# Attention on one core: turned maxima put in the bank of a narrow chunk, causal mask added in halves of 64 rows

**Profiler page.** How to read it: one execution, slowest core, us unless ns; L and a number is a source line. 1 busy time by engine, 2 the same in 40 slices (tenths; PEclk the granted TensorE clock), 3 DMA queues, 4 the chain that set the end, 5 groups by cost and what they waited for, 6 DMA issues and landing times. The chain is left out here.

```text
span 880.7 us, 16804 instructions
## 1 busy us (share of the span) xinstructions
PE 691.7 (79%) x6365; PEld 342.2 (39%) x6399; DVE 588.4 (67%) x1133; ACT 431.2 (49%) x934; POOL 240.1 (27%) x327
## 2 busy tenths in 40 slices
PE   3857999778295579999999999999988863549991
PEld 2425579777251112222223222323334431126761
DVE  5595844333566988889889888788865328863432
ACT  2341415444162048789788888877766630001220
POOL 2472346777367600000000000000101000034742
PEclk9885899999797569899999999999999965668996
DMA  5001506555336900300000000001000104001404
GB/s 184 1 12 41 163 25 168 156 153 143 111 108 118 124 12 2 101 3 5 3 5 17 16 6 6 6 4 32 8 7 6 61 13 143 1 15 59 148 28 158
DMA packets 34961, 52.24 MB, mean 59 GB/s; under 512 B 8433, under 2 KB 16561, under 8 KB 34882
## 3 DMA queue, kind: packets, MB, share of 16 engines
q1 hardware_dynamic: 26914, 36.60, 13.5%
q0 software_dynamic: 6816, 12.47, 7.4%
q10 hardware_dynamic: 1152, 2.10, 0.6%
HBM read 39.90 MB, written 13.34 MB: 60 GB/s over the span
## 5 line engine op out<-in xcount | busy, mean ns | idle before, releaser
L1661 ACT ACTIVATE probs<-st 128x512 f32<-128x512 f32 (+3 forms) x640 | 306.1, 532 | 132.7 <-PE st L1487 111.5
L1588 DVE TENSOR_REDUCE chunk_max<-max 128x2 f32<-128x1024 f32 x192 | 224.3, 1217 | 21.7 <-PE max L1448 20.3
L1506 PE MATMUL o_acc<-probs,v_all 128*9 128x256 f32 (+3 forms) x2816 | 178.0, 342 | 6.3 <-ACT xc_s L1653 4.5
L1448 PE MATMUL max<-kop,qop 48*128 48x512 bf16 (+3 forms) x576 | 103.7, 378 | 29.3 <-DVE chunk_max L1588 19.0
L1487 PE MATMUL st<-qop,kop 51*128 51x512 bf16 (+3 forms) x576 | 104.9, 361 | 10.7 <-ACT probs L1661 7.2
L1690 POOL CAST max_parts<-neg_max 128x16 bf16<-128x16 f32 x16 | 3.2, 203 | 335.6 <-DVE neg_max L1599 335.6
L1506 PEld LDWEIGHTS o_acc<-probs,v_all 128*9 128x9 f32 x2816 | 46.8, 90 | 88.0 <-issue 43.6
L1883 ACT ACTIVATE act_g<-g_ps 128x320 f32<-128x320 f32 x32 | 14.0, 437 | 114.2 <-PE u_ps L1845 114.2
L1487 PEld LDWEIGHTS st<-qop,kop 51*128 51x128 bf16 x576 | 28.1, 93 | 103.0 <-ACT probs L1661 93.8
L1448 PEld LDWEIGHTS max<-kop,qop 48*128 48x128 bf16 x576 | 26.8, 96 | 92.1 <-DVE chunk_max L1588 46.7
L820 PE MATMUL hid<-x_slots,w 128*128 128x128 f32 x312 | 43.2, 283 | 15.4 <-issue 15.4
(11 more groups left out here) (319 smaller groups left out, 1049.3 us busy)
## 6 DMA issues: line engine op xcount, KB each, us to landing
w<-in_wx SPq DMA_DIRECT2D x39, 258.0 KB, 3.0
qk_parts<-parts_sb SPq DMA_DIRECT2D x8, 384.0 KB, 2.5
w_all<-in_wx SPq DMA_DIRECT2D x8, 320.0 KB, 4.7
qop<-qk_parts POOLq DMA_DIRECT2D x36, 64.0 KB, 7.3
h_rows<-hn SPq DMA_DIRECT2D x8, 256.0 KB, 2.3
xc_s<-y_two SPq DMA_DIRECT2D x8, 256.0 KB, 5.4
y_second<-y_two ACTq DMA_DIRECT2D x8, 256.0 KB, 5.9
y_two<-in_zeros SPq DMA_DIRECT2D x1, 2048.0 KB, 9.5
```

The source lines that it names most:

```text
L1448: last = pe.matmul(bank[:, a, k * width:(k + 1) * width], S.qop[rows(a), 2 * i + p, blk(4 * g + r, 128)], S.kop[rows(a), 2 * i + p, TB * c ...
L1506: last = pe.matmul(o_ps[32 * j:32 * j + VW, start:stop], S.v_all[:, tile, QUAD * i + j, :], probs[:, s % NPROBS, j, start:stop], start=(fi ...
L1588: dve.tensor_reduce(own[:, r, 2 + c, p, :], bank[:, :, :], AX.X, ALU.max).then_inc(chunk_done, 1)
L1661: act.activation(probs[:, s % NPROBS, j, off:TB], st_ps[n % 3][:, off:TB], ACT.Exp, scale=DK ** -0.5).then_inc(st_free, 1)
```

**Old kernel.**

| what | value |
|---|---|
| median of 3 runs | 884.13 us (883.0 to 884.99) |
| the profiled execution | 882.54 us, span 880.7 us |
| TensorE matmuls (PE) | busy 691.7 us, 79% |
| VectorE (DVE) | busy 588.4 us, 67% |
| ScalarE (ACT) | busy 431.2 us, 49% |
| mean granted TensorE clock | 0.878 of full |

**Reference program.**

```python
# b=1, s=2048, H=16, DK=8; proj gives (b, H, s, DK)
q, k, v = (proj(Wq, bq), proj(Wk, bk), proj(Wv, bv))
scores = jnp.einsum('bhqd,bhkd->bhqk', q, k) / np.sqrt(DK).astype(np.float32)
causal = jnp.tril(jnp.ones((s, s), dtype=bool))
scores = jnp.where(causal[None, None], scores, jnp.float32(-1000000000.0))
attn = jax.nn.softmax(scores, axis=-1)
out = jnp.einsum('bhqk,bhkd->bhqd', attn, v)
```

**Change tried.** Three things change. The turn of unit u-1 no longer takes a chunk buffer of its own: a narrow chunk of unit u (row block 1, 256 of 512 columns in each bank) is moved to the fourth place, and the turn writes columns 256 to 384 of its first bank behind the scores, so one signal and one buffer serve both. The matrix that is turned is padded with zeros from 48 to 128 columns. The mask of a pair of banks is added by four matmuls of 64 rows and 256 columns, alternating between the lower and upper half of the rows, in place of two of 128 rows and 512 columns; the triangular matrix is laid out in halves for that. The constants of `interleave` follow, so the order of issue is computed anew. A wait is added ahead of the load of the rows of maxima.

```diff
@@ -1209,7 +1209,10 @@
             _own += [(_u, "rest", _r, _pairs, _g, 128 * _r) for _pairs in (((0, 1),) if _r < 3 else ((0,), (1,)))]
     _own += [(_u, "diag", 0, (_p,), _g, TB) for _p in range(2)]
     if _u:
-        TURNS[len(CHUNKS) + min(TURN_DELAY, len(_own))] = _u - 1
+        _narrow = [c for c in _own if c[2] == 1 and c[1] == "rest"][0]
+        _own.remove(_narrow)
+        _own.insert(TURN_DELAY, _narrow)
+        TURNS[len(CHUNKS) + TURN_DELAY] = _u - 1
     CHUNKS += _own
 TURNS[len(CHUNKS)] = NU - 1
 NCH = len(CHUNKS)
@@ -1228,9 +1231,9 @@
 def interleave():
 
 
-    seen, mask, tail, move, round_trip = 0.06, 0.55, 0.17, 0.1, 6.0
+    seen, mask, tail, move, round_trip = 0.06, 0.3, 0.17, 0.1, 6.0
     taken, drawn, given, used = [None] * NCH, [None] * (QUAD * NS), [None] * (2 * NS), [None] * (HALVES * NS)
-    copied, rows, turned, parts = [None] * NU, [None] * NU, [None] * NU, [None] * NU
+    copied, rows, parts = [None] * NU, [None] * NU, [None] * NU
     dve, act, pe, at = 0.0, 0.0, 0.0, 0
     act_work = []
     for s, x in enumerate(STEPS):
@@ -1260,11 +1263,10 @@
         ready = {}
         if n <= NCH:
             free = taken[n - 2] + seen if n >= 2 else 0.0
-            turn = n in TURNS and turned[TURNS[n]] is None
-            if turn:
+            if n == NCH:
                 ready["turn"] = max(free, parts[TURNS[n]] + seen)
-            elif n < NCH:
-                ready["chunk"] = max(free, turned[TURNS[n]] + seen) if n in TURNS else free
+            else:
+                ready["chunk"] = max(free, parts[TURNS[n]] + seen) if n in TURNS else free
         if m < 2 * NS and rows[STEPS[m // 2][0]] is not None and (m == 0 or drawn[2 * m - 2] is not None):
             ready["scores"] = max(rows[STEPS[m // 2][0]], drawn[2 * m - 2] + seen if m else 0.0)
         if h < HALVES * NS and drawn[QUAD * (h // HALVES) + 3] is not None:
@@ -1288,11 +1290,14 @@
             u = TURNS[n]
             pe += 0.2
             dve = max(dve, pe + seen) + 0.27
-            turned[u], rows[u] = dve, dve + round_trip
-            if n == NCH:
-                n += 1
+            rows[u] = dve + round_trip
+            n += 1
         elif pick == "chunk":
             pe += chunk_columns(n) * 0.21e-3 + 0.01 + (mask if CHUNKS[n][1] == "diag" else 0.0)
+            if n in TURNS:
+                pe += 0.15
+                dve = max(dve, pe + tail + seen) + 0.27
+                rows[TURNS[n]] = dve + round_trip
             dve = max(dve, pe + tail + seen) + chunk_columns(n) * 1.04e-3 + 0.155
             taken[n] = dve
             if n in LAST_CHUNK:
@@ -1340,10 +1345,11 @@
         o_sb = S.xc[:, 0:2 * TB].rearrange("p (a t) -> p a t", a=2)
         chunk_max = sb("chunk_max", [128, 2, 4, NB + 1, 2, 2])
         causal_t, wr1 = S.causal_t, S.wr1
-        later, same = causal_t[:, 0, :, :], causal_t[:, 1, :, :]
+        later_key, later_query, same = causal_t[:, 0, 0:2, :], causal_t[:, 0, 2:4, :], causal_t[:, 1, :, :]
         neg_max = sb("neg_max", [128, 2, 4, 2, 2])
         max_rest = sb("max_rest", [128, 4, 2, 2])
-        max_parts = sb("max_parts", [128, 2, 2, 3, 2, 4], BF16)
+        max_pieces = sb("max_parts", [128, 2, 128], BF16)
+        max_parts = max_pieces[:, :, 0:48].rearrange("q k (a s p r) -> q k a s p r", a=2, s=3, p=2)
         max_turned = sb("max_turned", [48, 2, 128], BF16)
         probs = sb("probs", [128, NPROBS, QUAD, TB])
         max_ps = [ps(f"max{n}", [128, 2, TB]) for n in range(2)]
@@ -1358,7 +1364,7 @@
         ops_in = [None] + [sem(f"ops_in{i}") for i in range(1, NQ)]
         scores_ready, chunk_done = sem("scores_ready"), sem("chunk_done")
         neg_max_ready, split, parts_ready = sem("neg_max"), sem("max_split"), sem("max_parts")
-        turn_ready, turn_done, max_stored = sem("turn_ready"), sem("turn_done"), sem("max_stored")
+        turn_done, max_stored = sem("turn_done"), sem("max_stored")
         max_rows_in = [sem(f"max_rows_in{k}") for k in range(ROWS_AHEAD)]
         st_ready, st_free, probs_free = sem("st_ready"), sem("st_free"), sem("probs_free")
         o_free, o_out = sem("o_free"), [sem("o_out0"), sem("o_out1")]
@@ -1370,6 +1376,10 @@
         def unit_sums(i):
             bank = max_ps[1][:, 1, 144 * i:144 * (i + 1)] if i < NQ - 1 else max_ps[0][:, 0, 0:144]
             return bank.rearrange("p (t j c) -> p t j c", t=4, c=VW)
+
+        def turned_at(u):
+            n = TURN_AT[u]
+            return max_ps[n % 2][:, 0, 256:384]
 
         slots, dma_order, late = interleave()
 
@@ -1381,6 +1391,8 @@
                 sp.dma_start(A["max_rows"][u].rearrange("a s p (r q) -> (a s p r) q", q=128),
                              max_turned[:, u % 2, :]).then_inc(max_stored, 16)
                 sp.wait_ge(max_stored, 16 * (u + 1))
+                if u >= ROWS_AHEAD:
+                    sp.wait_ge(st_free, QUAD * FIRST_STEP[u - ROWS_AHEAD] + 1)
                 for a in range(2):
                     sp.dma_start(S.qop[HEAD_B * a + KP:HEAD_B * a + KM, 2 * i:2 * i + 2, blk(g)],
                                  A["max_rows"][u, a]).then_inc(max_rows_in[u % ROWS_AHEAD], 16)
@@ -1416,7 +1428,7 @@
         @block.tensor
         def _(pe):
             pe.wait_ge(S.causal_in, 32)
-            pe.wait_ge(o_zeroed, 3)
+            pe.wait_ge(o_zeroed, 4)
 
             def rows(a):
                 return slice(HEAD_B * a, HEAD_B * a + KP)
@@ -1425,6 +1437,24 @@
                 return slice(HEAD_B * a, HEAD_B * a + KM)
 
             loaded = set([0])
+
+            def half_rows(a):
+                return slice(64 * a, 64 * (a + 1))
+
+            def mask(banks, which):
+
+                for c in range(2):
+                    for a in range(2):
+                        h = half_rows(a)
+                        last = pe.matmul(banks[a].rearrange("p (r k) -> p r k", r=4)[:, :, blk(c, 64)], which[h, c, :], same[h, :, h],
+                                         start=False, stop=(c == 1))
+                        if c == 1:
+                            yield last
+
+            def turn(u, start):
+
+                return pe.matmul(turned_at(u), max_pieces[:, u % 2, :], same[:, 0, :],
+                                 start=start, stop=True)
 
             def chunk(n):
                 u, kind, r, pairs, c, width = CHUNKS[n]
@@ -1434,36 +1464,38 @@
                     pe.wait_ge(ops_in[i], 18 * 16)
                 if n >= 2:
                     pe.wait_ge(chunk_done, n - 1)
+                if n - 2 in TURNS:
+                    pe.wait_ge(turn_done, TURNS[n - 2] + 1)
                 bank = max_ps[n % 2]
                 if kind == "diag":
                     for r in range(4):
                         for a in range(2):
                             pe.matmul(bank[:, a, blk(r, 128)], S.qop[rows(a), 2 * i + pairs[0], blk(4 * g + r, 128)],
                                       S.kop[rows(a), 2 * i + pairs[0], blk(4 * g + r, 128)], start=(r == 0), stop=False)
-                    for a in range(2):
-                        last = pe.matmul(bank[:, a, :], later[:, 0, :], same.rearrange("p r k -> p (r k)"), start=False, stop=True)
+                    for last in mask([bank[:, a, :] for a in range(2)], later_key):
+                        pass
                 else:
                     for k, p in enumerate(pairs):
                         for a in range(2):
                             last = pe.matmul(bank[:, a, k * width:(k + 1) * width], S.qop[rows(a), 2 * i + p, blk(4 * g + r, 128)],
                                              S.kop[rows(a), 2 * i + p, TB * c:TB * c + width], start=(k == 0),
-                                             stop=(k == len(pairs) - 1))
+                                             stop=(k == len(pairs) - 1 and (a == 1 or n not in TURNS)))
+                if n in TURNS:
+                    pe.wait_ge(parts_ready, TURNS[n] + 1)
+                    last = turn(TURNS[n], False)
                 last.then_inc(scores_ready, 1)
 
-            def turn(u):
-                n = TURN_AT[u]
-                pe.wait_ge(parts_ready, u + 1)
-                pe.wait_ge(chunk_done, n - 1)
-                pe.matmul(max_ps[n % 2][0:48, 0, 0:128], max_parts[:, u % 2, :, :, :, :].rearrange("q a s p r -> q (a s p r)"),
-                          same[:, 0, :], start=True, stop=True).then_inc(turn_ready, 1)
+            def last_turn():
+                pe.wait_ge(parts_ready, NU)
+                pe.wait_ge(chunk_done, NCH - 1)
+                turn(NU - 1, True).then_inc(scores_ready, 1)
 
             def chunks(first, end):
                 for n in range(first, end):
-                    if n in TURNS:
-                        turn(TURNS[n])
-                        pe.wait_ge(turn_done, TURNS[n] + 1)
                     if n < NCH:
                         chunk(n)
+                    else:
+                        last_turn()
 
             def scores(s, p):
                 u, kind, kt, off = STEPS[s]
```

(21 more changed lines are left out.)

**Forecast.** The prediction took TensorE to bound the attention stage, VectorE some 1.7 us per 40 behind. Mask (14 to 20 us) and turn (about 6) made 20 to 26 us, about 60 per cent realised: 884.1 - 14 = 870 us, range 862 to 879.

**Effect.** New time over old: 0.9752, so faster.

| | before | after |
|---|---|---|
| median | 883.57 us (882.51 to 884.99, 4 runs) | 862.77 us (858.61 to 863.81, 4 runs) |
| ratio, with its 95% interval | 1 | 0.9752 (0.9721 to 0.9783) |
| profiled execution, its span | 882.54, 880.7 us | 858.61, 856.5 us |

The kernel became 21 to 22 us faster, where 14 were forecast; 862.8 us is the lower edge of the range (862 to 879), and the ratio times the median before, 861.7 us, lies just outside it. The whole attention, from the first reduction of a chunk to the last product, went from 444.4 us (271.4 to 715.8) to 423.4 us (269.2 to 692.6). It falls in two parts, and they moved in opposite ways: the stretch of the chunks, until the last reduction to maxima starts, and the tail, in which only steps are left.

What follows compares the result with a forecast made beforehand.

Steps and rivals of the forecast that it cites:

- The mask: Four matmuls of 64 rows, two side by side, save 0.22 to 0.31 us for each of 64 masks, 14 to 20 us.
- doubled weight loads: In the mask, four weight loads in place of two may keep back a part of the saving; no size given.
- 60 per cent: Share of the 20 to 26 us of TensorE's time expected to be realised in the kernel's time: 14 us.
- The turn: Inside a chunk that waits anyway, it ends TensorE's 6.2 us and VectorE's 13.4 us idle: about 6 us of TensorE's path.
- Order of issue: The new order might make ScalarE starve at unit boundaries; part of the case that ends at about 888 us.
- the strongest way to the other side: Half-row masks don't run side by side, weight loads cost the saving, ScalarE starves: about 888 us; chance of slower 0.07.
- The new wait: Ahead of the reload of maxima, it looks four units back, so it should be met long before.

**Why the prediction was right in direction and too small.**

**What bounds the stretch.** The prediction took TensorE as the limit, with VectorE 1.7 us per 40 behind it. TensorE is one of two limits. When 18 us of spare reductions were put on VectorE alone, at the turns of the changed kernel, the stretch of the chunks grew by 9.3 us (346.9 to 356.2) and the kernel took 868.8 us (ratio 0.9836, against 0.9752 without them); when 7 us of spare matmuls were put on TensorE alone, it grew by 4.3 us and the kernel took 869.0 us (0.9828). In the last eight units, all at full clock, 9.5 us on VectorE cost 5.0 us and 3.6 us on TensorE cost 3.6. Both engines hand two buffers to and fro; a microsecond on TensorE is paid in full there, and one on VectorE, which was taken for slack, by half.

**The mask: right mechanism, upper edge of its size.** 14 to 20 us of TensorE's time were counted, from the mask's own 0.53 us against 0.22 us for a half-row pair. Measured are 20 us: from the eight small matmuls ahead of the mask to the work behind it 0.86 us passed before, and 0.46 to 0.53 us pass now where nothing is waited for; over all 64 masks, waits included, it is 59.6 us before and 39.3 with the mask alone changed. The prediction left out the gap on the other side: between the eight small matmuls and the mask 0.33 us passed before and 0.22 us now. The Trainium skill, "TensorEngine Tiling (Array Packing)", Key Properties, says that a change of the tiling mode drains TensorE. The trace agrees where work goes over from 64 rows or fewer to 128: 0.33 us from the small matmuls to the old mask against 0.22 to the new one, and 0.31 us from the new mask to a product of 128 rows against 0.23 to half-row work, so about 0.1 us each time. The way back isn't seen by itself: the old mask took 0.53 us whether half-row work or a product followed. The fear that doubled weight loads would keep a part back did not come true: four loads take 0.15 us and overlap. With the mask changed alone, in exactly the old order of issue, the kernel took 873.9 us against 889.1 us, ratio 0.984 (0.9769 to 0.9911): 14 us, where 60 per cent of 14 to 20 would be 8 to 12.

**The turn: the step that failed.** "About 6 us of TensorE's path and as much slack for VectorE" was counted, so some 4 us of time. With the turn changed alone the kernel took 872.3 us against 889.1 us, ratio 0.9845 (0.9783 to 0.9907): 14 us by itself. The turn used up one of two chunk buffers, so VectorE sat idle twice: 13.4 us in all until the turn was there, which the prediction had before it and took for slack, and 7.4 us until the next chunk had refilled that buffer, which it did not look for. Together 20.8 us, of which 2.7 us were left; the stretch of the chunks became 20.1 us shorter with this change alone (11.2 of 111.9 us in its last eight units, at full clock). How much of it came by VectorE's two waits and how much by TensorE's wait for the copy (6.2 us) isn't settled, as spare work put back on either engine lengthened the kernel by about the same 7 us.

**How much reached the end.** 60 per cent of 20 to 26 us were counted. The share was about right (21 us less attention for 33.6 us less stretch is 63%); the sum that it was taken of was too small by the turn, and its reason was another. What was lost was not lost in the long units, where VectorE went from 85% to 92% busy without stopping the gain, but given back in the tail: the steps left over when the chunks end took 76.5 us in place of 63.9. Ten ScalarE instructions, 4 us of exponentials and copies, moved there with the turn; and TensorE's granted clock in the tail was 0.73 in place of 0.89. An estimate puts half of the 12.6 us on each: a variant with the same instructions, in which only the order within each mask differs, had 0.88 and a tail of 70.2 us, 6.3 below the 76.5, and over its own executions 0.88 went with 857 to 858 us and 0.859 with 863.5 us.

The lower clock goes with the mask, and no one had counted it. Over the whole run it was 0.876 to 0.886 in all 19 executions with the old masks (the kernel before and the turn alone) and 0.859 to 0.875 in all 22 with the new masks that alternate between the halves; with the same masks taken bank by bank it was 0.880 to 0.882 in three of four. Losing 22 us at full clock would by itself bring 0.878 to 0.875, an estimate. Why it is lower with these masks isn't shown.

**Order of issue.** It was named as a danger in the strongest way to the other side. For the mask it does nothing: that change took 873.9 us in the old order and 873.7 us in the one computed anew. The turn can't be changed without a new order, so there its part wasn't separated.

**The new wait.** The prediction said that the wait ahead of the reload of maxima would be met long before. It was for 11 of 12 units; for the last one it let the loads leave 4.55 us after the store, which had landed after 2.7. TensorE never waited for these rows, so it cost no time.

**The main cause.** Two gains, each 14 us when made alone (0.984 and 0.9845, 8 to 20 us by their intervals), 22 us together (0.9752, 0.9721 to 0.9783): masks of half-row matmuls, and turns that no longer take a chunk buffer. In the stretch of the chunks they add up: 12.0 us with the mask alone, 20.1 with the turn alone, 33.6 with both. The product of the two ratios is 0.9687, 6 us below what was measured together; the intervals of the parts are as wide as that, so whether they overlap in the whole time isn't shown.

**What to carry to other kernels.**

The idle time of an engine next to the busiest one isn't all slack when the two pass a pair of buffers to and fro (half of a loss on VectorE was paid here): read both sides of a hand-over, the wait for the small item and the wait for the buffer that it blocked, and sum them over all of its occurrences. When matmuls are re-tiled, measure from the group ahead to the group behind, as a change of tiling can cost ahead of the group as well as behind it. And when a stretch is shortened, look at what is left behind it: 12.6 of 33.6 us were given back in the tail here. Lengths of a stretch are compared where the granted clock is the same.

**What was not expected of the hardware.**

Going over from matmuls on half of the rows or fewer to matmuls on all rows cost about 0.1 us at full clock (0.33 us against 0.22 to the mask, 0.31 against 0.23 from it). The order of the four half-row matmuls of a mask doesn't matter to its duration: 0.22 us either way.

TensorE's clock falls in the tail, in which TensorE is busy 66.1 of 76.5 us. Windows of 5 us of the kernel after:

```profile
620.00:625.00 5.00, 3.73 (x53) 1.61 (x46) 2.15 (x2) 4.30 (x12) 0.00 (x0) 0.85 0.00 1
625.00:630.00 5.00, 5.00 (x33) 0.79 (x31) 2.92 (x13) 2.91 (x6) 1.27 (x2) 0.50 0.08 16
...
645.00:650.00 5.00, 4.98 (x58) 3.36 (x56) 0.00 (x0) 1.53 (x4) 0.00 (x0) 0.50 0.01 3
```

0.50 is the lower of its two levels, 1.2 GHz in place of 2.4. The clock fell between 623 and 624 us (0.73 in the mean of that microsecond, 1.00 before it, 0.50 behind it); TensorE was busy 0.61 us from 622 to 623 and 0.32 us from 623 to 624. At the lower level it is busy all of the next window, but with 33 matmuls where the window before did 53. What decides between 0.73 and 0.88 for the same instructions in the tail was not found.
